# The transposed row maxima move from the first to the third place of a slot, and two PSUM banks swap their order

### What is the reference?

```python
mod = (_silu(c) @ wmod).reshape(32, 6, 1, -1)
sa, ca, ga, sb, cb, gb = (mod[:, i] for i in range(6))
ga, gb = (2 * (g >= 0) - 1) * max(|g|, 0.25)          # both gates
h = layernorm(x) * (1 + ca) + sa
q, k, v = split(h @ Wqkv)                             # 16 heads of 16
logits = q k^T / 4 + slope[head] * (j - i)            # causal: j <= i
x = x + ga * (softmax(logits) @ v) @ Wout
h = layernorm(x) * (1 + cb) + sb
x = x + gb * ffn(h)                                   # layernorm, 256 -> 1024, gelu, layernorm, 1024 -> 256
```

### What was edited?

The transpose of the row maxima moves on TensorE from behind pair 0 to behind pair 2 of its slot, and its negation on VectorE from unit 1 to unit 5. The transposed sums become order 0 (bank 0) and the transposed maxima order 1 (bank 1); GpSimd waits for the counter of the new bank.

```diff
-MT, OT = 0, 1
+OT, MT = 0, 1
...
-                        pool.wait_ge(misc_ok[0], misc_uses_before(b, s, MT) + 1)
+                        pool.wait_ge(misc_ok[MT], misc_uses_before(b, s, MT) + 1)
...
-                        if u == 1 and there(b + m):
+                        if u == 5 and there(b + m):
 
                             n_mt = GROUPS * (b + m) + mg
                             dve.wait_ge(mt_ps, n_mt + 1)
...
                         if pair == 0:
+                            if there(b - 1):
+                                transpose_values(misc_free(b, s, OT), b - 1, s)
+                            else:
+                                misc_skip(b, s, OT)
+                        if pair == 2:
                             if there(b + m):
                                 transpose_max(misc_free(b, s, MT), b + m, mg)
                             else:
                                 misc_skip(b, s, MT)
-                            if there(b - 1):
-                                transpose_values(misc_free(b, s, OT), b - 1, s)
-                            else:
-                                misc_skip(b, s, OT)
                         if s == 0 and pair in (2, 4):
```

### What did one profiled run look like?

The page is one execution under the profiler, slowest core; times in us unless marked ns, Lnnn a source line. Parts: engine busy times, 40 slices in busy tenths (PEclk is TensorE's granted clock), DMA queues, the critical chain, the costliest instruction groups (busy, mean ns, idle before and its releaser), DMA issues. The chain is left out here.

```text
span 2398.9 us, 59847 instructions
## 1 busy us (share of the span) xinstructions
PE 2271.4 (95%) x23622; PEld 1652.4 (69%) x23622; DVE 1701.1 (71%) x4089; ACT 1634.5 (68%) x2958; POOL 863.8 (36%) x1013
## 2 busy tenths in 40 slices
PE   4999999999999999999999999994899999999997
PEld 3566666666666666666666666662699999999996
DVE  5677777777777777777777777763777777777764
ACT  3566676667666666667666766661788888888873
POOL 2222232223222322223222322222566666666643
PEclk8799999999999999999999999997899999999999
DMA  6223422333233322332233323213233233333221
GB/s 238 92 78 107 135 85 84 110 123 98 84 107 107 118 84 83 110 130 92 84 110 120 102 84 102 98 52 116 82 94 91 91 94 97 97 91 90 69 60 47
DMA packets 184395, 235.93 MB, mean 98 GB/s; under 512 B 19859, under 2 KB 127891, under 8 KB 183861
## 3 DMA queue, kind: packets, MB, share of 16 engines
q1 hardware_dynamic: 174916, 227.64, 29.0%
q0 software_dynamic: 9200, 4.47, 0.8%
HBM read 92.33 MB, written 35.85 MB: 53 GB/s over the span
## 5 line engine op out<-in xcount | busy, mean ns | idle before, releaser
L431 ACT ACTIVATE probs<-ex_bank 128x512 f32<-128x512 f32 x1280 | 701.2, 595 | 356.1 <-PE ex_bank L695 352.1
L667 PE MATMUL mx_bank<-k_st,q_st 63*128 63x256 f32 (+2 forms) x2048 | 587.8, 375 | 15.9 <-DVE row_max L552 13.8
L682 PE MATMUL ex_bank<-q_st,k_st 64*128 64x256 f32 (+2 forms) x2048 | 577.0, 371 | 16.0 <-ACT probs L431 15.2
L667 PEld LDWEIGHTS mx_bank<-k_st,q_st 63*128 63x128 f32 x2048 | 308.9, 188 | 181.1 <-issue 57.7
L318 POOL DMA_DIRECT2D q_st<-neg_max x256 | 141.1, 554 | 746.7 <-PE ex_bank L695 633.0
L552 DVE TENSOR_REDUCE row_max<-mx_bank 128x1 f32<-128x512 f32 x512 | 331.3, 684 | 83.9 <-PE mx_bank L695 82.2
L788 PE MATMUL pv_bank<-probs,v_ones 128*32 128x512 f32 (+3 forms) x4096 | 328.5, 439 | 0.3 <-ACT probs L431 0.3
L1187 DVE SCALAR_TENSOR_TENSOR f_ulo<-ut_ps,gain,f_uhi 128x512 fp32r<-128x512 f32 x256 | 192.2, 751 | 192.5 <-ACT f_uhi L1056 192.4
L682 PEld LDWEIGHTS ex_bank<-q_st,k_st 64*128 64x128 f32 x2048 | 300.0, 186 | 41.4 <-ACT probs L431 35.1
L555 DVE TENSOR_REDUCE row_max<-mx_bank 128x1 f32<-128x384 f32 x512 | 280.7, 548 | 0.0
L695 PE MATMUL mx_bank<-masks 64*128 64x64 bf16 (+1 forms) x3584 | 279.0, 197 | 0.0
(11 more groups left out here) (156 smaller groups left out, 4950.0 us busy)
## 6 DMA issues: line engine op xcount, KB each, us to landing
q_st<-dense_q_hi SPq DMA_DIRECT2D x128, 256.0 KB, 2.5
k_st<-dense_k_hi SPq DMA_DIRECT2D x128, 256.0 KB, 3.2
x<-in_x SPq DMA_DIRECT2D x32, 512.0 KB, 5.5
q_st<-dense_q_lo SPq DMA_DIRECT2D x64, 256.0 KB, 2.5
k_st<-dense_k_lo SPq DMA_DIRECT2D x64, 256.0 KB, 3.3
res<-in_x SPq DMA_DIRECT2D x32, 512.0 KB, 4.1
x_rows<-res SPq DMA_DIRECT2D x32, 512.0 KB, 4.5
f_x<-x_rows SPq DMA_DIRECT2D x32, 512.0 KB, 3.7
```

Of the source, the lines that this page charges most:

```text
L431: act.activation(probs[g % 2][:, u, :], ex_bank[u % 2][:, :], ACT.Exp).then_inc(exp_ok, 1)
L667: pe.matmul(bank[:, at:at + keys], q_st[q][rows, pair, P * block_:P * block_ + P], k_st[q][rows, pair, 0:keys], start=(half == 0), stop=False)
L682: pe.matmul(bank[:, at:at + T - first], k_st[q][rows, pair, P * keys:P * keys + P], q_st[q][rows, pair, first:T], start=(half == 0), stop= ...
```

### What were the times without the change?

| | before |
|---|---|
| time, median of 3 runs | 2400.23 us (2395.91 to 2402.4) |
| the profiled execution: its time / its span | 2400.67 us / 2398.9 us |
| TensorE busy, share of the span | 2271.4 us, 95% |
| VectorE busy | 1701.1 us, 71% |
| ScalarE busy | 1634.5 us, 68% |
| GpSimd busy | 863.8 us, 36% |
| mean granted TensorE clock | 0.981 |

### What was predicted before the run?

It took TensorE, almost without a pause in the attention stage, to bound the kernel: 2400 - 12 (sums) + 37 (slot 0's projection) + 2 (slot 3) = 2427 us, between 2406 and 2442.

### Faster or slower?

Change in run time: +2.9%.

| | before | after |
|---|---|---|
| time, median | 2399.36 us | 2470.66 us (2465.81 to 2472.21) |
| ratio, 95% interval | | 1.0294 (1.0274 to 1.0315) |
| span of the profiled execution | 2398.9 us | 2464.0 us |

The change costs 71 us; 27 were forecast. The clock is not in it: the mean granted clock is 0.984 after and was 0.981 before.

The account below looks back on a forecast made before the run.

Parts of the forecast that it names:

- TensorE sets the end in the attention stage: Attention stage: TensorE works almost without a pause, so whatever makes it wait adds to the end and hardly anything else does.
- Its only waits: TensorE over 800 us of the attention stage: waits only 9.6 us on the transposed sums and 6.6 us on ScalarE.
- Slot 0's output projection waits for the negated maxima in its bank, 37 us: Slot 0, second bank: the projection starts some 1.15 us late, once for each of 32 batches, adding 37 us.
- The transposed sums no longer wait for k_lo, 12 us back: Sums move to the bank free early: waits of 0.3 us behind k_lo's subtraction, 19 us in all, go; about 12 credited.
- Slot 3's transposed attention meets the same bank, 2 us: Slot 3: the transposed attention needs the same bank, but stands behind a value projection; 2 us added.
- The transpose itself only changes place: TensorE's transpose of the maxima, moved within its slot: no term in the sum for the move itself.
- The row of the maxima reaches its next slot in time: Hand-over to the next slot: the row of the maxima still arrives in time; no term in the sum.

### Why was the prediction wrong?

It forecast 2427 us, slower by 27; the kernel took 2470.66 us, slower by 71. The direction and the largest single term held; one step failed, and two terms had the wrong size. (A batch has slots 0 to 3, a slot has pairs 0 to 4, a pair has two units of scores; the weighted values come behind pairs 1 and 3.)

- **TensorE sets the end in the attention stage.** Right: one batch takes 48.77 us before and 50.89 after in the timeline of the weight loads, and 2.12 us times 32 batches is 68 of the 71 us. "Its only waits" held for the matmuls alone: in the same 800 us the weight loads of the kernel before waited 18.9 us for k_lo (the low part of k, which VectorE computes) and 14.5 us for ScalarE.
- **Slot 0's output projection waits for the negated maxima in its bank, 37 us.** Right. With the move in slot 0 alone, on top of the swapped banks, the kernel took 36 us more (2428.72 against 2392.84 us), and the projection's first load stands 1.18 us later, where 1.15 were forecast. The scores of pair 3 need nothing from that bank, yet they start only behind the projection, 2.86 us after the transpose of x where it was 2.00. The Trainium skill, PSUM — Partial Sum Buffer, section Engine vs sequencer instructions, says that matmuls start and complete in program order; the trace agrees, with the projection and pair 3 later by the same 0.86 us behind the transpose of x.
- **The transposed sums no longer wait for k_lo, 12 us back.** The sign was right, the size was not: the swap of the banks by itself gave 5 us (2392.84 against 2398.12 us). Of the 0.36 us that the wait took in slots 2 and 3, 0.11 was won. Another 0.10 stays, because the maxima now wait for k_lo, and pair 1 takes 1.29 us instead of 1.14; the prediction had named this limit and still credited too much.
- **Slot 3's transposed attention meets the same bank, 2 us.** The place was right, the size was not: pair 3 of slot 3 stands 2.49 us behind pair 2 instead of 2.05, and 0.44 us in each of 32 batches is 14 us. The value projection ahead of it covers the late negation only in part.
- **"The transpose itself only changes place."** This is the step that failed, and it holds the largest part of the missing 44 us. With every negation as late but the transposes left behind pair 0, the kernel took 2446.95 us, so moving the transposes as well cost 24 us, where the prediction had nothing. Behind pair 0 the transpose was free: ScalarE must finish two exponentials, 1.09 us, before the exact scores of unit 3 can go on, and in slots 2 and 3 VectorE's maximum of unit 0 comes just as late. Take the transpose away and TensorE waits there by as much longer: pair 0 to the values stays at 3.04 us in slot 1, and the exact scores' weight loads wait for ScalarE 78 times in 800 us instead of 32. Behind pair 2 of slots 1 and 2 no wait is there to cover it, so the same transpose adds its 0.32 us to TensorE's queue: 0.32 x 64 = 20 us. In slots 0 and 3 the wait for the negation covers it, and there it costs nothing of its own.
- **The row of the maxima reaches its next slot in time.** Nearly so: over the whole execution the exact scores' weight loads waited for that row 7 times, 4.2 us in all, and before not once. Of 15 batches, slot 0's first scores took 0.10 to 0.15 us longer in 4, and slot 2's 0.64 us longer in one, some 2 us over the stage by their mean, an estimate. In the longest the trace names this row as what they waited for; for slot 0 it names nothing, and the cause stays open there. Such batches show in every run with late negations in slots 1 to 3, and in none of the 15 with the banks alone or with slot 0 alone.

So the main cause is two costs on TensorE, less 5 us from the banks. The late negation by itself costs 54 us (2446.95 against 2392.84 us with the banks alone): 38 us in slot 0's projection, 14 us in slot 3's transposed attention. The transposes cost 24 us more, because in slots 1 and 2 they left a place where TensorE waited anyway for one where it does not. By place it is 36 us in slot 0 and 40 us in slots 1 to 3. Either way the sum is within 2 us of the 71 (54 + 24 - 5 and 36 + 40 - 5). The run with late negations and the transposes behind pair 0 tells this from a rival by which the late negation alone does it all. What covered the old place was shown by cutting the changed kernel's exponentials of units 0 and 1 to half their columns in slots 1 to 3: it took 2457.79 us, 13 less, and pair 1 of slot 1 fell from 1.65 to 1.23 us, while slots 2 and 3, where VectorE's maximum ends at the same time, kept their 1.71.

The trace of the kernel before could have shown this, but not in its list of waits: a wait that other work fills has no row there. Its timeline has it: in slot 1 the exponential of unit 1 ended at 996.07 us and the scores of unit 3 loaded their first weights at 996.12, right behind it. With no slack between the two, taking 0.32 us of work away ahead of them could give nothing.

### What carries over to other kernels?

On the engine that sets the end, an instruction costs nothing where a wait behind it ends at the same time with or without it (here behind pair 0, and behind pair 2 of slots 0 and 3), and its full time elsewhere (0.32 us behind pair 2 of slots 1 and 2); before moving one, ask of both places which wait ends last behind it, and look in the timeline for a releaser that ends just as the next load starts. When a shared buffer is used in turn, moving one use moves the wait of the next use too: look who takes the buffer next, and how soon.

### What did the runs show that was not expected?

The transpose of the maxima is two weight loads of 0.11 us in all, but the next weight load comes 0.32 us after its start, 0.21 us of it idle time put down to "issue", at either place; that gap, not the load, is most of what it costs. Halving the columns of an exponential from 512 to 256 took it from 595 to 381 ns, so it kept nearly two thirds of its time.
